# Reordering the seam between an attention stage and an expert stage, and the first splits of a layer kernel

## The chip, the cores and the metric

The kernel runs on one core of one Trainium2 chip, written by hand for its engines: TensorE (PE) multiplies matrices, VectorE (DVE) and ScalarE (ACT) work on tiles, GpSimd (POOL) does small arithmetic and indirect DMAs, SyncE (SP) issues the plain DMAs. Every engine runs its own list of instructions in the order written, and the lists meet only at semaphores: an instruction that waits holds up everything behind it on its engine. The metric is the device time of one execution in microseconds.

## The reference

One layer over x of shape 32 batches x 512 tokens x 256 channels. What is computed, cut to what matters:

```
xn  = layernorm(x)                                  # over the 256 channels
q, k, v = xn @ Wq + bq, xn @ Wk + bk, xn @ Wv + bv  # 16 heads of 16
scores  = (q k^T) * decay_mask                      # no softmax; mask 0.95^(i-j) for i >= j
o   = (scores v) @ Wo + bo
att = group norm of o over (16 channels, all 512 tokens), * gamma + beta
probs   = softmax(xn @ gate_w) over 8 experts
for each batch and expert: the 128 tokens of largest prob
y   = gelu(xn[tokens] @ w1[e]) @ w2[e] * prob       # 256 -> 1024 -> 256
out = x + att + scatter_add(y)
```

Everything is float32. The kernel splits an operand into a high and a low part, and takes a product as high x high + high x low + low x high: so each weight and each activation that enters such a product has a "hi" copy and a "lo" part that is the difference of the full value and the hi copy.

## The kernel before

**First stage: attention, a software pipeline over batches.** `one(b)` exists on every engine and is run for b = -2 to 30. In it PE works on scores and values of batch b, queries, keys and values of batch f = b + 1, the output projection of batch a = b - 1, and the transposes of l = b + 2. DVE makes the low parts (`x_split`, `a_split`), masks the scores (`masked`), takes the group norm's moments (`group_moments`, `group_averages`, `group_means`), adds the residual (`residual`), and does the gate's softmax in 19 small steps a pair of batches (`softmax`, of which an odd pass does steps 0 to 9 and the following even pass steps 10 to 18), and last in a pass masks the running states of the next batch (`states`), for which PE waits at the start of the next pass's scores. ACT makes the high parts (`x_high`, `attn_high`), moves products out of PSUM with their bias, and multiplies the projected rows by the group norm's factors (`scaled`), which POOL computes (`group_factor`). PE then transposes the scaled rows (`turn_y`), and DVE adds them to x.

**Around the start.** In pass -2 ACT writes the hi copies of the query and key weights, then normalises batch 0, then its hi part, and last the hi copy of the value weights into `vg_hi`. DVE's `split_weights` makes the low parts of the weights in the order query, key, value, output, gate, and only behind it comes `x_split(0)`. PE's first `query_key` waits for five steps of `w_split` and for both halves of x's low part. SP's load of expert 0's first weights also waits for five steps of `w_split`, as it writes over the staged weights.

**The seam.** Batch 31 has no pass of its own: behind pass 30 each engine has an epilogue written out by hand, in which batch 31's attention ends while the first tokens of the expert stage (`transposes(0)`, `high_of_x(0, i)`, `low_of_x(0, i)`, `x_sum(0, i)`, `product1(0)`, `product5(0)`, `product2(0)`) are prepared. PE's order there is: scores of 31, projection of 30, the group sums of 30, `transposes(0)`, the rest of 31's scores and values, `product1(0)`, `turn_y(30)`, `product5(0)`, `last_project` (31), `product2(0)`, and then the expert steps.

**Second stage: experts.** 64 steps of 512 gathered tokens (8 experts, 8 groups of 4 batches), each with seven products by a fast matrix scheme (`product1` to `product7`) and the down projection (`down`). The weights of the next expert are staged by SP into `s1` (w1) and `s2` (w2), and turned into hi and lo copies by ACT and POOL during the steps. ACT's first use of expert 1's w2 is `high_w2` in step 0, behind a wait for `w2_in`.

**SP's queue** at the seam: `one(30)` and `one(31)` there store one batch's rows and load the next batch's x into the single tile `res`; the store waits for `res_ready` (DVE's `residual`), and the load for the store's landing. Between the two stands the load of expert 1's w2 into `s2`, which waits for `first_lo` (POOL's split of expert 0's w2).

In the rows PE's line 1385 is `query_key`, `project` or `last_project`, 1527 `values`, 1565 the second half of `running_state`, 1608 `turn_y`, 1700 one of the seven products; DVE's 1113 is `split_weights`, 1138 `x_split`, 1131 `a_split`, 1146 `states`, 151 to 178 the softmax, 1245 `x_sum`; ACT's 813 is `attn_high`, 878 `scaled`, 966 `high_of_x`.

Of the kernel before, what the change touches and what calls it, by code (L numbers as in the profile page):

```python
# [20 lines left out]
F32 = mybir.dt.float32  # L21
# [12 lines left out]
DH = D // P  # L34
# [54 lines left out]
class Routing:  # L89
# [46 lines left out]
    def softmax_step(self, dve, pair, k, scored):  # L136
# [8 lines left out]
        if k == 0:  # L145

            wait_apart(dve, scored, 2 * pair + 2, self.passed)
        else:
            dve.wait_ge(self.soft, self.STEPS * pair + k)
        if k == 0:  # L150
# [90 lines left out]
def layer(nc, x, xn_d, out, wq, wk, wv, wo, gw, w1, w2, bvr, cst_d, vec_d):  # L241
    with ExitStack() as ctx:
# [250 lines left out]
        def _(sp):  # L493
# [42 lines left out]
            for b in range(B - 3, B):  # L536
                one(b, b % 2)

            sp.wait_ge(first_lo, 11)
            sp.dma_start(s2[:], w2_v[1]).then_inc(w2_in, 16)  # L540
            one(B, 0)
            sp.wait_ge(res_ready, 2 * B)
            sp.dma_start(out_v[B - 1], res[:]).then_inc(out_stored, 16)

# [260 lines left out]
        def _(act):  # L805
# [254 lines left out]
                projected(B - 2, h)  # L1060
            for i in range(4):
                high_of_x(0, i)
            for s in range(2):
                attn_high(B - 1, s)
            for h in range(DH):
                scaled(B - 2, h)
            copy_first(0, "A")
            high_of_x(0, 4)
            copy_first(0, "B")
# [26 lines left out]
        def _(dve):  # L1096
# [7 lines left out]

            def split_weights():
                dve.wait_ge(consts_in, 16 * 8)
                for i in range(4):
                    if i < 3:
                        dve.wait_ge(w_hi_act, i + 1)
                    else:  # L1110
                        dve.wait_ge(w_hi_pool, 1)
                    hi = vg_hi[:, :, 0:D] if i == 2 else w_hi[i][:]
                    dve.tensor_tensor(w_lo[i][:], wst[:, i], hi.bitcast(F32), ALU.subtract).then_inc(w_split, 1)
                dve.wait_ge(w_hi_pool, 2)
                dve.tensor_tensor(vg_hi[:, :, D + E:], gst_w[:], vg_hi[:, :, D:D + E].bitcast(F32),
                                  ALU.subtract).then_inc(w_split, 1)

            def masked(b, n):
# [64 lines left out]
            def one(b, par):  # L1183
# [33 lines left out]
                if has(b + 2):  # L1217
                    for h in range(DH):
                        x_split(b + 2, h)
                if has(a):  # L1220
                    for j in range(2):
                        residual(a, j, fb[j])
                if b != MID:
                    softmax(b, par)
                if has(f):
                    states(f, fp)
# [122 lines left out]
                a_split(B - 2, s)  # L1349
            masked(B - 1, 0)  # L1350
            masked(B - 1, 1)
            softmax(B - 1, 1)
            for h in range(DH):
                group_moments(B - 2, h)
            group_averages(B - 2)
# [7 lines left out]
            low_of_x(0, 1)  # L1363
            low_of_x(0, 2)
            x_sum(0, 3)
            for s in range(2):
                a_split(B - 1, s)
            for j in range(2):
# [9 lines left out]
        def _(pe):  # L1378
# [22 lines left out]
            def query_key(b, f, j):  # L1401

                h, i = j % 2, j // 2
                if b == -1 and j == 0:

                    pe.wait_ge(w_split, 5)
                if j == 0:
                    pe.wait_ge(xlo_ready, 2 * f + 2)
                if j < 2:
                    if has(b - 2):  # L1410
                        pe.wait_ge(res_ready, 2 * b - 4 + j + 1)
                else:
                    pe.wait_ge(q32_ready, 2 * f + h + 1)
                cols = slice(h * P, (h + 1) * P)
                product(fb[h][:], [p for c in range(DH) for p in
                                   three(w_hi[i][:, c, cols], w_lo[i][:, c, cols],
                                         x_hi[:, c, :], x_lo[:, c, :])]).then_inc(qk_mm, 1)
# [22 lines left out]
            def value_gate(b, f, t):  # L1440

                bank = fb[t % 2]
                if t >= 2:
                    pe.wait_ge(v_out, TT * f + t - 1)
                elif has(b - 1):
                    pe.wait_ge(o_ready, 2 * (b - 1) + t + 1)
                else:
                    pe.wait_ge(k32_ready, 2 * f + t + 1)
# [464 lines left out]
```

## Time and profile before

| What | Value |
|---|---|
| three runs | 2282.57, 2319.09 and 2320.07 us, median 2319.09 us |
| profiled execution | 2279.31 us |
| its span, first to last instruction | 2277.4 us |
| PE busy (matmuls) | 2199.7 us, 97% of the span |
| PE weight loads | 2034.8 us, 89% |
| DVE, ACT, POOL busy | 67%, 61%, 56% |
| mean granted TensorE clock | 0.993 |
| chain that ended last | PE 53%, and 1% or less for each other engine |

The profiled execution stands beside the lowest of the three runs; the two others lie 1.6% above. TensorE's granted clock has two levels here, 1.2 and 2.4 GHz, shown as 0.50 and 1.00. The span falls into the start (0 to 35 us), the attention passes (to about 850 us, some 26.5 us a pass), the seam (850 to 890 us) and the 64 expert steps (to the end, 21.3 us a step once they run evenly).

### The profile page before, as it was taken

To read this page: it belongs to the slowest core of one execution; us is meant where nothing else is said; L and a number is where in the kernel's file an instruction comes from. 1 tells how busy PE (TensorE), PEld (TensorE's weight loads), DVE (VectorE), ACT (ScalarE), POOL (GpSimd) and SP (SyncE) were. 2 spreads that over 40 slices of the span, in tenths; PEclk is the share of its full clock that TensorE was granted. 3 is DMA by queue.
4 is the path that set the end of the run, shared out by engine and by line. 5 is a ranking of instruction groups with operands and counts; after the bars stand their busy time and mean duration, and the time that the engine had idled before them with its cause. 6 is when DMAs were issued, how large, how long until landed. Compare 5 with 4: busy or idle time off the path is not lost.

```text
span 2277.4 us, 81411 instructions
## 1 busy us (share of the span) xinstructions
PE 2199.7 (97%) x34252; PEld 2034.8 (89%) x34252; DVE 1525.3 (67%) x3103; ACT 1390.5 (61%) x2553; POOL 1277.5 (56%) x2012
## 2 busy tenths in 40 slices
PE   6999999999999997999999999999999999999998
PEld 5777777777777776999999999999999999999998
DVE  3555555566666656997777776776776776776775
ACT  5555556655556654665666666666666666666664
POOL 4444444444555544764656676666666666666553
PEclk9999999999999998999999999999999999999999
DMA  3232222222222321242323333323333333332332
GB/s 123 68 95 87 86 78 78 77 88 94 87 78 78 96 74 61 57 88 44 57 45 78 64 46 72 71 46 74 69 47 76 65 47 80 61 49 48 54 50 35
DMA packets 129368, 157.72 MB, mean 69 GB/s; under 512 B 11008, under 2 KB 118656, under 8 KB 129024
## 3 DMA queue, kind: packets, MB, share of 16 engines
q0 software_dynamic: 49152, 67.14, 18.2%
q1 hardware_dynamic: 79872, 85.54, 11.8%
q8 instruction: 272, 4.46, 0.8%
q14 instruction: 72, 0.59, 0.1%
HBM read 85.53 MB, written 67.11 MB: 67 GB/s over the span
## 4 chain that ended last, share of the span: by engine, by line
PE 53%; POOL 1%; issue 0%; DVE 0%; ACT 0%; DVEq 0%; POOLq 0%
PE attn L1781 27%; PE scores L1700 17%; PE front L1700 7%; PE front L1690 2%; POOL out L720 0%; POOL out L800 0%; DVE rows L211 0%; DVE topi L207 0%; DVE top L202 0%; DVE hidden L1265 0%; DVE xs_lo L1235 0%; ACT y L951 0%; DVE rows L223 0%; POOL scatter_idx L700 0%; PE scores L232 0%
## 5 line engine op out<-in xcount | busy, mean ns | idle before, releaser
L1781 PE MATMUL attn<-w_hi,g_hi 128*128 128x256 f32 x2048 | 571.3, 279 | 0.2
L1781 PE MATMUL attn<-w_lo,g_hi 128*128 128x256 f32 x2048 | 565.5, 276 | 0.0
L1781 PE MATMUL attn<-w_hi,g_lo 128*128 128x256 f32 x2048 | 565.4, 276 | 0.0
L989 ACT ACTIVATE hidden<-hidden 128x512 f32<-128x512 f32 x384 | 235.8, 630 | 259.4 <-DVE hidden L1265 259.2
L1781 PEld LDWEIGHTS attn<-w_hi,g_hi 128*128 128x128 f32 x2048 | 384.7, 188 | 0.7 <-DVE g_lo L1276 0.4
L1781 PEld LDWEIGHTS attn<-w_lo,g_hi 128*128 128x128 f32 x2048 | 384.7, 188 | 0.0
L1781 PEld LDWEIGHTS attn<-w_hi,g_lo 128*128 128x128 f32 x2048 | 384.4, 188 | 0.0
L1700 PE MATMUL scores<-xs_hi,w_hi 128*128 128x256 f32 x1280 | 356.4, 278 | 11.1 <-DVE xs_lo L1235 8.7
L1700 PE MATMUL scores<-xs_hi,w_lo 128*128 128x256 f32 x1280 | 355.3, 278 | 0.0
L1700 PE MATMUL scores<-xs_lo,w_hi 128*128 128x256 f32 x1280 | 355.0, 277 | 0.0
L1276 DVE TENSOR_TENSOR g_lo<-hidden,g_hi 128x512 fp32r<-128x512 f32 x512 | 340.5, 684 | 9.3 <-ACT g_hi L993 6.7
L1265 DVE TENSOR_TENSOR hidden<-front,hidden 128x512 f32<-128x512 f32 x256 | 176.2, 688 | 253.6 <-PE front L1700 244.7
L710 POOL DMA_INDIRECT xg<-xn_rows,step_idx x256 | 275.6, 1077 | 100.3 <-issue 63.0
L720 POOL DMA_INDIRECT out<-y,scatter_idx x128 | 214.4, 1675 | 206.9 <-ACT y L951 177.4
L720 POOL DMA_INDIRECT out<-res,scatter_idx x124 | 206.7, 1667 | 181.5 <-ACT res L951 146.0
L1700 PEld LDWEIGHTS scores<-xs_hi,w_hi 128*128 128x128 f32 x1280 | 242.0, 189 | 13.0 <-issue 11.7
L1700 PEld LDWEIGHTS scores<-xs_lo,w_hi 128*128 128x128 f32 x1280 | 241.9, 189 | 0.0
L1700 PEld LDWEIGHTS scores<-xs_hi,w_lo 128*128 128x128 f32 x1280 | 241.9, 189 | 0.0
L1265 DVE TENSOR_TENSOR hidden<-scores,hidden 128x512 f32<-128x512 f32 x256 | 168.7, 686 | 63.2 <-PE scores L1700 63.2
L1125 DVE TENSOR_TENSOR s_sb<-scores,cst 128x1024 f32<-128x1024 f32 x128 | 149.8, 1212 | 81.8 <-PE scores L1492 81.8
L612 POOL TENSOR_TENSOR v_parity<-v_unbiased,bv_rows 128x256 f32<-128x256 f32 x128 | 92.5, 732 | 145.9 <-ACT v_unbiased L850 143.4
L993 ACT ACTIVATE g_hi<-hidden 128x512 fp32r<-128x512 f32 x256 | 161.9, 633 | 6.1
(182 smaller groups left out, 5154.8 us busy)
## 6 DMA issues: line engine op xcount, KB each, us to landing
x<-in_x SPq DMA_DIRECT2D x32, 512.0 KB, 4.6
w_stage<-in_w SPq DMA_DIRECT2D x16, 1024.0 KB
xn_rows<-xn SPq DMA_DIRECT2D x32, 512.0 KB, 3.1
res<-in_x SPq DMA_DIRECT2D x32, 512.0 KB, 3.8
out<-res SPq DMA_DIRECT2D x32, 512.0 KB
xg<-xn_rows,step_idx POOLq DMA_INDIRECT x256
out<-y,scatter_idx POOLq DMA_INDIRECT x128
out<-res,scatter_idx POOLq DMA_INDIRECT x128
```

The costliest lines, as they stand in the source:

```text
L612: pool.tensor_tensor(own, spread(vraw[:, t, 0:D]), spread(bv[:]), ALU.add).then_inc(vm_ready, 1)
L710: pool.indirect_dma_start(xg[k][:], None, xn_d, bass.IndirectOffsetOnAxis(idx[:, k:k + 1], 0)).then_inc(gathered, 16)
L720: pool.indirect_dma_start(out_rows, bass.IndirectOffsetOnAxis(sidx[:, k:k + 1], 0), y[g % 2][:, k, :], None, compute_op=ALU.add).then_inc( ...
L989: act.activation(own(q, p), src, ACT.Gelu).then_inc(g_ready, 1)
L993: act.activation(quadrant(g_hi, q, p), own(q, p), ACT.Copy).then_inc(gh_act, 1)
L1125: dve.tensor_tensor(s_sb[z][:, banks, :].rearrange("p k (g i) -> p (k g) i", i=SUB), sbk[:, banks, :].rearrange("p k (g i) -> p (k g) i", ...
L1265: dve.tensor_tensor(dst, a, b, ALU.add).then_inc(sum_ready, 1)
L1276: dve.tensor_tensor(quadrant(g_lo, q, p), own(q, p), quadrant(g_hi, q, p).bitcast(F32), ALU.subtract).then_inc(gl_ready, 1)
L1690: last = pe.transpose(tb[:, h, k * P:(k + 1) * P], xg[k][:, h * P:(h + 1) * P], ident)
L1700: last = pe.matmul(dst, w_[par][:, w, cols], x__[:, x_, :], start=first and m == 0 and i == 0, stop=i == 2, skip_group_check=True)
L1781: last = pe.matmul(yb[k % 2][:, 0:D], g_[:, m, cols], w, start=start and m == first and i == 0, stop=end, skip_group_check=True)
```

## The change

Five edits, none of which adds or takes away an arithmetic instruction:

1. `split_weights` leaves out the value weights; their low part is made by a new function, `split_value_weights`, behind `x_split(0)`. PE's first `query_key` waits for two steps of `w_split` instead of five, and the first `value_gate` waits for five.
2. On ACT `scaled(30)` moves ahead of `attn_high(31)`.
3. On DVE the second half of the pair (28, 29)'s softmax leaves pass 30, and the first half of the pair (30, 31)'s leaves its place ahead of `group_moments(30)`; both stand behind `x_sum(0, 3)`, ahead of `a_split(31)`.
4. Since the two now follow each other directly, the first step of every pair but the first also waits for the last step of the pair before.
5. On SP the load of expert 1's w2 moves behind `one(31)`: behind the store of batch 30's rows and the load of batch 31's x.

```diff
@@ softmax_step
             wait_apart(dve, scored, 2 * pair + 2, self.passed)
+            if pair:
+                dve.wait_ge(self.soft, self.STEPS * pair)
@@ sync
+            one(B, 0)
             sp.wait_ge(first_lo, 11)
             sp.dma_start(s2[:], w2_v[1]).then_inc(w2_in, 16)
-            one(B, 0)
@@ scalar
             for i in range(4):
                 high_of_x(0, i)
+            for h in range(DH):
+                scaled(B - 2, h)
             for s in range(2):
                 attn_high(B - 1, s)
-            for h in range(DH):
-                scaled(B - 2, h)
@@ vector, split_weights
-                for i in range(4):
+                for i in (0, 1, 3):
...
+            def split_value_weights():
+                dve.wait_ge(w_hi_act, 3)
+                dve.tensor_tensor(w_lo[2][:], wst[:, 2], vg_hi[:, :, 0:D].bitcast(F32),
                                   ALU.subtract).then_inc(w_split, 1)
@@ vector, one
                 if has(b + 2):
                     for h in range(DH):
                         x_split(b + 2, h)
+                if b == -2:
+                    split_value_weights()
...
-                if b != MID:
+                if b != MID and b != B - 2:
                     softmax(b, par)
@@ vector, epilogue
             masked(B - 1, 0)
             masked(B - 1, 1)
-            softmax(B - 1, 1)
             for h in range(DH):
                 group_moments(B - 2, h)
...
             x_sum(0, 3)
+            softmax(B - 2, 0)
+            softmax(B - 1, 1)
             for s in range(2):
                 a_split(B - 1, s)
@@ tensor
                 if b == -1 and j == 0:
-                    pe.wait_ge(w_split, 5)
+                    pe.wait_ge(w_split, 2)
...
             def value_gate(b, f, t):
                 bank = fb[t % 2]
+                if b == -1 and t == 0:
+                    pe.wait_ge(w_split, 5)
```

The lines of the changed kernel are shifted by a few numbers (DVE's 1138 is 1145 there, ACT's 813 is 815, 878 is 880).

DVE at the start, pass -2 (w_lo_53 to w_lo_56 are the low parts of the query, key, value and output weights), before and in the change:

```order
L1113 TENSOR_TENSOR w_lo_53<-w_stage,w_hi_50 128x512 [waits w_hi_by_act,consts_in]
L1113 TENSOR_TENSOR w_lo_54<-w_stage,w_hi_51 128x512 [waits w_hi_by_act]
L1113 TENSOR_TENSOR w_lo_55<-w_stage,vg_hi 128x512 [waits w_hi_by_act]
L1113 TENSOR_TENSOR w_lo_56<-w_stage,w_hi_52 128x512 [waits w_hi_by_pool]
L1115 TENSOR_TENSOR vg_hi<-gate_stage,vg_hi 128x2x8 [waits w_hi_by_pool]
L1138 TENSOR_TENSOR x_lo<-front,x_hi 128x512 [waits xhi_ready] x2
```

```order
L1114 TENSOR_TENSOR w_lo_53<-w_stage,w_hi_50 128x512 [waits w_hi_by_act,consts_in]
L1114 TENSOR_TENSOR w_lo_54<-w_stage,w_hi_51 128x512 [waits w_hi_by_act]
L1114 TENSOR_TENSOR w_lo_56<-w_stage,w_hi_52 128x512 [waits w_hi_by_pool]
L1117 TENSOR_TENSOR vg_hi<-gate_stage,vg_hi 128x2x8 [waits w_hi_by_pool]
L1145 TENSOR_TENSOR x_lo<-front,x_hi 128x512 [waits xhi_ready] x2
L1122 TENSOR_TENSOR w_lo_55<-w_stage,vg_hi 128x512 [waits w_hi_by_act]
```

The value weights' part (w_lo_55) has gone from third place to last, behind x's low part.

ACT in the epilogue of the attention stage (hidden_100 and hidden_98 are copies of the first and fifth product, a_hi batch 31's high part, o_80 batch 30's projected rows), before and in the change:

```order
L966 ACTIVATE xs_hi<-x_sums 128x512 [waits x_sum_ready]
L813 ACTIVATE a_hi<-attn 128x8x64 [waits av_done] x2
L878 ACTIVATE o_80<-o_80,gn_b,gn_s 128x512 [waits gn_ready] x2
L971 ACTIVATE hidden_100<-scores 128x512 [waits first_product_mm]
L978 ACTIVATE hidden_98<-scores 128x1024 [waits fifth_product_mm]
```

```order
L968 ACTIVATE xs_hi<-x_sums 128x512 [waits x_sum_ready]
L880 ACTIVATE o_80<-o_80,gn_b,gn_s 128x512 [waits gn_ready] x2
L815 ACTIVATE a_hi<-attn 128x8x64 [waits av_done] x2
L973 ACTIVATE hidden_100<-scores 128x512 [waits first_product_mm]
L980 ACTIVATE hidden_98<-scores 128x1024 [waits fifth_product_mm]
```

The scaling of batch 30's rows now stands ahead of the wait for batch 31's values (av_done).

DVE in the same epilogue of the changed kernel, from the last x sum on; before, the softmax rows stood one pass earlier and ahead of the group moments, and a_lo followed x_sums directly:

```order
L1254 TENSOR_TENSOR x_sums<-front,x_sums 128x256 [waits x_sum_ready]
L170 SCALAR_TENSOR_TENSOR softmax_q<-softmax_q,softmax_r 128x64 [waits softmax_step] x4
L180 TENSOR_TENSOR gate_scores<-softmax_q,softmax_red 128x4x16 [waits softmax_step]
L153 TENSOR_REDUCE softmax_red<-gate_scores 128x8 [waits softmax_step,scored]
L170 SCALAR_TENSOR_TENSOR softmax_q<-softmax_q,softmax_r 128x64 [waits softmax_step] x2
L1138 TENSOR_TENSOR a_lo<-attn,a_hi 128x8x64 [waits ahi_ready] x2
```

Nineteen softmax steps now stand between the last x sum and batch 31's low part.

## Rows read from the trace of the kernel before

**Rows 1.** The page, section 1: busy us (share), x instructions.

```profile
PE 2199.7 (97%) x34252; PEld 2034.8 (89%) x34252; DVE 1525.3 (67%) x3103; ACT 1390.5 (61%) x2553; POOL 1277.5 (56%) x2012
```

**Rows 2.** Waits of PE, whole span: total us, times, longest us.

```profile
PE scores L1492 <- DVE state L1146: 8.9, 16, 2.3
```

**Rows 3.** Timeline of PE, start: start us, us, what, idle before and releaser.

```profile
19.31 0.77 PE L1385 MATMUL front<-x_hi,w_hi 128*128 128x512 f32 x1 [3.97 <-DVE x_lo L1138]
...
22.43 0.41 PE L1385 MATMUL front<-x_lo,w_hi 128*128 128x512 f32 x1
```

**Rows 4.** Timeline of ACT, start.

```profile
15.44 0.60 ACT L873 ACTIVATE x_hi<-front 128x512 fp32r<-128x512 f32 x1 [0.26 <-PE front L1398]
```

**Rows 5.** Timeline of DVE, start.

```profile
16.59 0.69 DVE L1113 TENSOR_TENSOR w_lo<-w_stage,vg_hi 128x512 fp32r<-128x512 f32 x1 [4.41 <-ACT vg_hi L942]
...
17.88 1.28 DVE L1138 TENSOR_TENSOR x_lo<-front,x_hi 128x512 fp32r<-128x512 f32 x2
```

**Rows 6.** Timeline of PE, end of the attention stage.

```profile
869.96 1.65 PE L1527 MATMUL attn<-s_sb,v_parity 64*32 64x64 f32 x126 [1.27 <-issue]
874.26 0.93 PE L1527 MATMUL attn<-s_sb,v_parity 64*32 64x64 f32 x44 [2.65 <-issue]
...
880.91 1.94 PE L1608 MATMUL front<-cst,o 128*128 128x128 f32 x8 [2.86 <-issue]
882.50 0.56 PE L1700 MATMUL scores<-xs_hi,w_hi 128*128 128x256 f32 x1
...
885.21 0.63 PE L1385 MATMUL attn<-a_hi,w_hi 128*128 128x512 f32 x1
...
888.36 0.28 PE L1700 MATMUL front<-xs_hi,w_hi 128*128 128x256 f32 x1
```

**Rows 7.** Timeline of ACT, same stretch and the first expert step.

```profile
871.07 0.63 ACT L966 ACTIVATE xs_hi<-x_sums 128x512 fp32r<-128x512 f32 x1 [3.21 <-DVE x_sums L1245]
878.33 1.08 ACT L813 ACTIVATE a_hi<-attn 128x512 fp32r<-128x512 f32 x2 [6.62 <-remote]
879.30 1.51 ACT L878 ACTIVATE o<-o,gn_b,gn_s 128x512 f32<-128x512 f32 x2
...
903.10 0.73 ACT L1004 ACTIVATE w_hi<-w_stage 128x256 fp32r<-128x256 f32 x2
```

**Rows 8.** Timeline of POOL: the last of batch 30's group factors.

```profile
870.31 0.20 POOL L595 TENSOR_TENSOR gn_b<-vec,gn_m 128x2 f32<-128x2 f32 x1
```

**Rows 9.** Timeline of DVE, pass 30 and the epilogue.

```profile
850.46 0.99 DVE L168 SCALAR_TENSOR_TENSOR softmax_q<-softmax_q,softmax_r 128x64 f32<-128x64 f32 x4
...
855.15 0.62 DVE L1146 TENSOR_TENSOR state<-scores,cst 128x448 f32<-128x448 f32 x1 [2.46 <-PE scores L1565]
...
860.41 0.21 DVE L151 TENSOR_REDUCE softmax_red<-gate_scores 128x8 f32<-128x64 f32 x1
...
862.75 0.69 DVE L1152 BATCH_NORM_STATS2 o_stats<-o 128x6 f32<-128x512 f32 x1
863.73 0.69 DVE L1152 BATCH_NORM_STATS2 o_stats<-o 128x6 f32<-128x512 f32 x1 [0.29 <-ACT o L856]
...
872.82 0.41 DVE L1245 TENSOR_TENSOR x_sums<-front,x_sums 128x256 f32<-128x256 f32 x1
878.96 1.29 DVE L1131 TENSOR_TENSOR a_lo<-attn,a_hi 128x512 fp32r<-128x512 f32 x2 [5.73 <-ACT a_hi L813]
```

**Rows 10.** Timeline of SP's DMA issues: w2 of expert 1, then batch 31's x.

```profile
871.90 0.37 SPq L540 DMA_DIRECT2D w_stage<-in_w  x1
...
886.62 0.37 SPq L529 DMA_DIRECT2D res<-in_x  x1
```

**Rows 11.** Stretches: us, busy of PE, PEld, DVE, ACT, POOL, PEclk, DMA share, GB/s.

```profile
874.00:876.00 2.00, 1.74 (x48) 1.57 (x49) 0.00 (x0) 0.00 (x0) 1.57 (x2) 0.50 1.05 366
885.00:890.00 5.00, 4.94 (x26) 4.13 (x25) 0.73 (x2) 2.80 (x4) 0.00 (x0) 0.90 0.59 184
```

**Rows 12.** The page, section 3: the queue of instructions: packets, MB, share of 16 engines.

```profile
q8 instruction: 272, 4.46, 0.8%
```

More of the change, by code:

```diff
@@ L1111, in split_weights @@
                         dve.wait_ge(w_hi_pool, 1)
-                    hi = vg_hi[:, :, 0:D] if i == 2 else w_hi[i][:]
-                    dve.tensor_tensor(w_lo[i][:], wst[:, i], hi.bitcast(F32), ALU.subtract).then_inc(w_split, 1)
+                    dve.tensor_tensor(w_lo[i][:], wst[:, i], w_hi[i][:].bitcast(F32),
+                                      ALU.subtract).then_inc(w_split, 1)
                 dve.wait_ge(w_hi_pool, 2)
                 dve.tensor_tensor(vg_hi[:, :, D + E:], gst_w[:], vg_hi[:, :, D:D + E].bitcast(F32),
+                                  ALU.subtract).then_inc(w_split, 1)
+            def split_value_weights():
+                dve.wait_ge(w_hi_act, 3)
+                dve.tensor_tensor(w_lo[2][:], wst[:, 2], vg_hi[:, :, 0:D].bitcast(F32),
                                   ALU.subtract).then_inc(w_split, 1)
```

## The prediction, made before the changed kernel ran

> **What bounds the kernel now.** I read the page first: PE's matmuls are busy for 2199.7 of 2277.4 us [rows 1], so only time in which PE stands idle, or runs at the lower clock, can be won or lost. Then the waits of PE, and then the timelines of the two places that the change touches. At the start PE's first projection begins at 19.31 us after 3.97 us of idle time that DVE's low part of x ended, and its matmuls get faster only at 22.43 [rows 3]. At the seam PE stands three times: 1.27, 2.65 and 2.86 us, all put down to "issue" [rows 6]. The third, ahead of the transposes at 880.91, is in truth a wait on ACT: batch 30's rows were scaled from 879.30 for 1.51 us, to 880.81 [rows 7], and PE's transposes need them. ACT could have scaled them from 871.70, when its last x copy ended, for POOL's last factor was done at 870.51 [rows 8]; but it stood in front of batch 31's high part for 6.62 us first. PE's clock is low meanwhile: 0.50 at 874 to 876 us, and still over part of 885 to 890 [rows 11].
>
> **Edit 1, x's low part ahead of the value weights.** The second half of x's high part ends at 15.44 + 0.60 = 16.04 [rows 4]. DVE is then free: it stood idle for 4.41 us before 16.59, waiting for the value weights' high copy [rows 5], and in the change the output weights' and gate's parts fall into that hole. One half of the low part takes 1.28 / 2 = 0.64 to 0.69 us, so x is split at 16.04 + 0.04 + 0.69 = 16.77 instead of 17.88 + 1.28 = 19.16; PE begins 0.15 us later in both, 2.39 us earlier than now. The value weights' part follows at once and ends at about 17.5; its first user is the value product: covered by the 24 projection matmuls ahead of it, the first seven of which alone take 3.1 us [rows 3]. DVE's next statistics and SP's load of the first w1 (which waits for all five splits) also come earlier, not later. Nothing later is bound to an absolute time, so the gain stays. Its size hangs on the clock: now the fast matmuls come 22.43 - 19.31 = 3.1 us after the start. With the same lag the gain is 2.39. If the clock rose at 22.43 all the same, 2.39 us more would run at half speed: gain 1.2. I take 2.39, the nearer row being the start itself; ends 1.2 and 2.9 (a rise half a microsecond sooner).
>
> **Edit 2, batch 30 scaled first.** ACT scales from 871.70 to 873.2. PE finishes its first product at 880.91 - 2.86 = 878.05 [rows 6] and goes on with the transposes at once: 2.86 us. What then follows on PE, in order: eight transposes (to 882.50, 1.59 us), the fifth product (882.50 to 885.21, 2.71 us), batch 31's projection (885.21 to 888.36, 3.15 us), the second product [rows 6]. Here the clock matters again. PE restarted at 880.91, and with a granted clock of 0.90 over the 5 us from 885 [rows 11] the low level lasted to 886.0, so 5.1 us. From 874.26 PE would now run without a break; with the same lag the clock is up at 879.4. Then the transposes end at 879.6, the fifth product takes half, 1.36 us, to 881.0, and the projection, which lost 0.4 of its 3.15 us to the low clock, takes 2.75, to 883.7. Against 888.36 that is 4.6 us. The ends: if the clock rises at 886.0 all the same, the projection starts at 878.05 + 1.59 + 2.71 = 882.35 at the low level, where it takes 5.5 us; 3.65 of them pass until 886.0, the other 1.85 take 0.9, and the second product starts at 886.9: gain 1.4. With the lag of the start, 3.1 us, the projection would have to wait for batch 31's low part (880.25 as now) and end at 883.0: gain 5.4. I take 4.6, as the lag is that of the same place.
>
> **Edit 3, the softmax.** Nineteen steps go behind the last x sum, which ends at 872.82 + 0.41 = 873.23 [rows 9]. Ten took 862.75 - 860.41 = 2.34 us, so nineteen take 4.45, to 877.7, and batch 31's low part, queued behind them, still waits for ACT's high part (from 878.33 now, 0.6 us a half [rows 7]): covered, with 1.2 us to spare. If the high part comes earlier, the low part starts at 877.7 and ends at 879.0; PE wants it at 881.0. So moving the steps there costs nothing. What their leaving wins: ahead of the group moments nothing, since the second moment waits for ACT until 863.73 anyway; in pass 30 nothing either, because the state mask waited until 855.15 for PE's own matmuls, 2.46 us after the last step [rows 9]. If PE were quicker there, the mask could start at 850.6, up to 4.5 us earlier, as DVE would be free; that is the upper end, not the value.
>
> **Edit 4, the second wait** at the first step of the 14 pairs that stay in a pass. Behind that step in an odd pass stands the state mask, for which PE waits 16 times, 8.9 us in all [rows 2], so a cost there would be paid in full. The awaited step was done most of a pass earlier; I take 0. No row shows such a satisfied wait; the upper bound is one softmax step, 0.21 us [rows 9], in 14 passes: 2.9 us. Below 0 it can't be, since a wait only adds.
>
> **Edit 5, w2's load.** 1 MB now issued at 871.90 moves behind batch 31's x, issued at 886.62 now [rows 10] and some 2 us sooner in the change. Issued at about 885 it has until ACT's first use, 903.10 now [rows 7] and about 898.5 then: 13 us for 1 MB, which at the 366 GB/s seen [rows 11] takes 3 us and, shared with x's half megabyte, under 6. Covered; without cover ACT's queue, with batch 31's scaling behind that copy, would wait. Leaving 872 to 878 it makes room for the gather there; I count no gain, since the stalls of PE before it are of another kind. They start at 868.69 and 871.61, the first 3.2 us before the load's issue and the second 0.3 us before; that is the argument for instruction supply, of which the page has 272 packets of 16 KB [rows 12]. The Trainium skill, "Runtime: NRT & Kernel Launch", section Instruction fetch mechanics, says that each engine's instructions are refilled in 16 KiB blocks and that the cost of crossing a block is mostly hidden. The packet size agrees with the rows; "hidden" would leave the load as the cause of the second stall, and by it the sum below would be 2.65 us larger.
>
> **The sum.** 2.39 + 4.6 + 0 + 0 + 0 = 7.0 us off the profiled execution's 2279.31: 2272.3, so 2272. That execution stands beside the lowest of the three runs (2282.57), 39.8 us under the median of 2319.09; the runs lie at two levels, and nothing in the change touches what parts them. At the upper level the same sum gives 2312. Of the four executions shown two lie at each level, so each has a chance of about one half; I give the lower, at which the trace is.
>
> **The rivals.**
> - *The clock does not follow*, 0.15: 1.2 + 1.4 = 2.6 us, 2276.7. For it: a stretch of low clock that outlasts its cause is seen at 880 to 886. Against: at both places PE runs denser than now.
> - *The moved load was the cause of the 2.65 us stall*, 0.12: 7.0 + 2.65 us, 2269.7. For it: the DMA engines are full at 874 to 876 [rows 11] and ACT saw batch 31's values only at 878.33 though PE's last values row ends at 875.19. Against: the stall began before the load was issued. (It is what the rule of the page named above would come to.)
> - *The state mask was bound by the softmax* after all, if pass 30's matmuls are not slow next time, 0.08: 4.5 us more, 2267.8.
> - *Hidden anyway*, 0.07: PE's 2.86 us are a lack of instructions as "issue" says, the start's gain is eaten later: 2279.
> - *Slower*, 0.08: w2's load, together with batch 31's x, now falls on PE's second product and step 0 at about 885 to 891, and starves PE's instruction supply there: two stalls like those of 1.27 and 2.65 us [rows 6], and the low clock behind them, which lasted from 874.26 to 886.0, with 8.9 us of work in it at half speed, so 4.4 us lost: 8.3 us against the 7.0, 2280.6. It decides if a block of instructions has to come in between 885 and 891; matmuls of 256 and 512 columns use few instructions a microsecond, which speaks against it. That DMAs of all queues share the same 16 engines and interleave, as the Trainium skill says ("Trainium Kernel Development and Optimization", Key Constraints), is why a later load is not a free one; the trace's share of 1.05 agrees [rows 11].
>
> **Numbers.** The forecast has 0.50. At the lower level the cases reach from 2267 to 2281, with 0.14% between the profiled execution and the lowest run on top; at the upper level 2307 to 2321. The range must hold both levels for 8 in 10: 2266 to 2317 leaves out the two slow ends of the upper level and the tail of the fastest case. A measurement of this kernel tells about 2% from no change; none of the cases moves it by that much. Slower by over 2%: 0.02. Faster by over 2%: 0.06, nearly all of it a median at the lower level set against one at the upper. Within 2%: 0.92.
>
> **What would show it.** Start: PE's first projection at about 16.9 us, with less than 2 us of idle time before it, and the value weights' split behind x's. Seam: the transposes directly behind the first product with no idle time over 0.3 us, ACT's scaling ahead of its high part, and the clock back before the projection of batch 31; the distance from the stall's end (874.26 now) to the second product 9.5 us instead of 14.1. DVE: the low part of batch 31 not later than PE's fifth product. Wrong would be: PE waiting for that low part; a state-mask wait above 0.56 us a time in the even passes; ACT standing before w2's first copy in step 0; new idle time of PE between 885 and 900 us.

## The result, and the profile after

The changed kernel takes 2274.38 us in the median of six runs (2271.0 to 2322.4), the kernel before 2301.73 us in the six runs beside it (2282.57 to 2322.86). Runs of either kernel lie at two levels some 45 us apart, which part only in the expert steps (1387.5 to 1390.8 us from the second product to the end, or 1434.7 to 1435.9), so ratios and totals go by the lower runs and timelines up to there by any, and it is chance that the median of 2274.38 is made of lower runs. The ratio is 0.9958, 95% interval 0.9939 to 0.9976; run once more on another chip it was 0.996 (0.9935 to 0.9985). So the change wins about 0.4%, 9 to 10 us. The forecast was 7.0 us off the profiled execution; that one went from 2279.31 to 2271.0 us, 8.3 us. The size is near, but it is made of other parts than the prediction said, and the nearness is luck.

The page of the changed kernel, busy time, and its waits of PE (us in total, times, longest), answering to [rows 1, 2]:

```profile
PE 2195.2 (97%) x34252; PEld 2031.4 (90%) x34252; DVE 1525.9 (67%) x3103; ACT 1389.4 (61%) x2553; POOL 1274.6 (56%) x2012
```

```profile
PE attn L1540 <- issue: 14.0, 20, 2.7
...
PE scores L1505 <- DVE state L1153: 7.8, 16, 1.0
PE scores L1578 <- issue: 5.8, 11, 1.6
```

The state wait's longest is now 1.0 and was 2.3 us [rows 2]; the other fifteen come to 6.8 against 6.6.

**The start.** Timelines of PE, ACT and SP (start, us, what, idle before and releaser), answering to [rows 3]:

```profile
16.53 0.76 PE L1395 MATMUL front<-x_hi,w_hi 128*128 128x512 f32 x1 [1.56 <-DVE x_lo L1145]
...
19.64 0.40 PE L1395 MATMUL front<-x_lo,w_hi 128*128 128x512 f32 x1
...
27.95 0.63 PE L1480 MATMUL front<-cst,k 128*128 128x128 f32 x4 [0.95 <-ACT v_unbiased L852]
```

```profile
26.93 0.60 ACT L868 ACTIVATE xn<-x,ln_m,ln_r 128x256 f32<-128x256 f32 x1 [0.97 <-DMA xn_rows<-xn]
```

```profile
17.01 0.37 SPq L497 DMA_DIRECT2D w_stage<-in_w  x1
17.42 0.47 SPq L510 DMA_DIRECT2D w_stage<-in_w  x1
19.46 0.37 SPq L519 DMA_DIRECT2D xn_rows<-xn  x1
```

PE's idle time fell from 3.97 to 1.56 us, 2.41, and its clock rose 3.11 us after the start, as before. Yet pass 0 begins at 34.88 us and began at 35.60: only 0.72 is left. SP's two 1 MB loads of expert 0's weights, which wait for the splits, now come 2 us ahead of the store of batch 0's normalized rows; the store lands late, ACT's normalization of batch 1 waits 0.97 us for it, and PE 0.95 us behind ACT.

**The seam.** Timelines of PE and ACT, answering to [rows 6, 7]:

```profile
872.93 0.94 PE L1540 MATMUL attn<-s_sb,v_parity 64*32 64x64 f32 x45 [2.68 <-issue]
...
876.46 1.04 PE L1621 MATMUL front<-cst,o 128*128 128x128 f32 x8
877.25 0.36 PE L1713 MATMUL scores<-xs_hi,w_hi 128*128 128x256 f32 x1
...
881.49 0.28 PE L1713 MATMUL front<-xs_hi,w_hi 128*128 128x256 f32 x1
```

```profile
870.28 1.50 ACT L880 ACTIVATE o<-o,gn_b,gn_s 128x512 f32<-128x512 f32 x2
874.22 1.08 ACT L815 ACTIVATE a_hi<-attn 128x512 fp32r<-128x512 f32 x2 [2.43 <-PE attn L1540]
```

From the values' restart to the second product it is 8.56 us and was 14.10 [rows 6]; the transposes follow the first product at once, as forecast. And from pass 30's start to the values' restart it is 44.9 us and was 49.9, where the prediction had put nothing. The rest is scatter: from pass 0 to pass 30 the changed kernel's execution takes 4.35 us more, from the second product to the end 1.5 us less. With 0.72 us at the start and 10.50 at the seam that makes the 8.4 us between the two spans.

### The profile page after: what moved, and what is told of

It reads as the page before. It is cut to its first block, busy times and chain, and to the rows that moved or that the text cites. A ratio compares the mean times of both kernels' runs of the same rounds, so it can differ in the third digit from the quotient of the medians.

```text
span 2269.0 us, 81427 instructions
## 1 busy us (share of the span) xinstructions
PE 2195.2 (97%) x34252; PEld 2031.4 (90%) x34252; DVE 1525.9 (67%) x3103; ACT 1389.4 (61%) x2553; POOL 1274.6 (56%) x2012
## 4 chain that ended last, share of the span: by engine, by line
PE 54%; POOL 1%; issue 0%; DVE 0%; ACT 0%; DVEq 0%; POOLq 0%
PE attn L1794 27%; PE scores L1713 17%; PE front L1713 7%; PE front L1703 2%; POOL out L722 0%; POOL out L802 0%; DVE rows L213 0%; DVE topi L209 0%; DVE top L204 0%; DVE hidden L1274 0%; DVE xs_lo L1244 0%; ACT y L953 0%; DVE rows L225 0%; POOL scatter_idx L702 0%; PE scores L234 0%
```

## The experiments

The first four run one edit each; the next runs take one away. "Seam" is the time from PE's first matmul of pass 30 (its query and key products) to the second product.

**Edit 1 alone.**

> The kernel before with edit 1 alone (x's low part split ahead of the value weights). My theory: PE's first projection starts at 16.5 us instead of 19.31, but by the start of pass 0's first product (35.60 us in the kernel before) only 0.7 us of it is left, because the two 1 MB loads of expert 0 are now issued 2 us instead of 4 us ahead of the store of batch 0's normalized rows, the store lands late, ACT's next normalization waits for it about 1 us and PE behind that, and the clock falls once more at 30 us; the whole time moves by -0.7 us, plus or minus about 3 us from PE's pauses marked issue in the passes, which one more instruction on PE shifts. Rival (the prediction's): the gain stays, pass 0 starts at 33.2 and the time falls by 2.4 us.

```diff
-                for i in range(4):
+                for i in (0, 1, 3):
...
+                if b == -2:
+                    split_value_weights()
```

PE starts at 16.51 us, pass 0 at 33.94, 1.66 us earlier than in the kernel before: between the two expectations. The clock rose 5.6 us after the start here, not 3.1. So PE was late itself, and ACT's normalization of batch 1 began at 27.02 us directly behind ACT's copy of a value product (26.66 us, 0.40 long): no wait for the store shows, and none of PE behind it. The whole: 2275.1 to 2278.6 us in four runs, seam 56.7 us. (The ratios of edits 1, 2 and 3 to the kernel before are wide, from 0.973 to 1.003, and edit 5 has none, so the traces have to carry the verdicts.)

**Edit 2 alone.**

> The kernel before with edit 2 alone (batch 30's scaling ahead of batch 31's high part on ACT). My theory: PE's idle 2.86 us ahead of the transposes of batch 30 falls under 0.3 us, the clock is back 5 us earlier, and the stretch from PE's restart of the values (874.26 in the kernel before) to the second product takes 8.6 to 9.5 us instead of 14.1: 4.6 to 5.5 us off the whole. The stretch from batch 31's scores to the values' restart stays at 18.2 us. Rival: PE lacked instructions there, as issue says: 0 to 1 us. Rival two: DVE's nineteen softmax steps, which in the kernel before ran earlier, are no part of it, so the low part may be ready even sooner and the gain is the same as in the whole change.

```diff
+            for h in range(DH):
+                scaled(B - 2, h)
             for s in range(2):
                 attn_high(B - 1, s)
```

Restart to second product: 8.73 us, as my theory had it. But the runs with edit 2 left out show the same stretch short too (below), so this does not show the edit's worth. The whole, 2283.1 to 2286.6 us in three runs, gives no sign of 4.6 us: with edit 5 alone it is 2283.8 and 2284.4. And a surprise: PE waits 7.28 us for the state of pass 30.

**Edits 3 and 4 alone.**

> The kernel before with edits 3 and 4 alone (the softmax steps of batches 30 and 31 behind the last x sum; the second wait on each pair's first step). My theory now: the state mask of pass 30 runs directly behind DVE's residual, so pass 30 to batch 31's scores takes 29.4 instead of 31.7 us (2.2 us), and with the shorter pause the low clock behind it (856 to 862 us) goes, another 2.7 us: about 5 us off the whole. Rival (the prediction's): PE's own slow matmuls in pass 30 held the mask and not DVE, so nothing is won there: 0. A cost of edit 4 would show as longer waits of PE for the state mask than 0.56 us a time in the passes; I expect none.

```diff
+            if pair:
+                dve.wait_ge(self.soft, self.STEPS * pair)
...
-                if b != MID:
+                if b != MID and b != B - 2:
...
+            softmax(B - 2, 0)
+            softmax(B - 1, 1)
             for s in range(2):
                 a_split(B - 1, s)
```

Pass 30 to batch 31's scores: 28.63 us. The state's wait is 1.24 us, and the scores run at full clock behind it. The seam is 54.15 us, though edit 2 is absent. The whole, 2278.5 to 2284.3 us in three runs, scatters too much to show the 5 us expected.

**Edit 5 alone.**

> The kernel before with edit 5 alone (the second w2 load behind batch 31's x). My theory: no change of the time (0, plus or minus 2 us of scatter): PE's pauses of 1.27 and 2.65 us in batch 31's values are a lack of instructions and stay when the load is gone from there. Rival: the load starves the second of them, which then falls under 1 us, and 2.65 us are won.

```diff
+            one(B, 0)
             sp.wait_ge(first_lo, 11)
             sp.dma_start(s2[:], w2_v[1]).then_inc(w2_in, 16)
-            one(B, 0)
```

Timeline of PE with the load moved to 892.52 us:

```profile
879.38 1.58 PE L1527 MATMUL attn<-s_sb,v_parity 64*32 64x64 f32 x126 [1.69 <-issue]
883.06 0.94 PE L1527 MATMUL attn<-s_sb,v_parity 64*32 64x64 f32 x44 [2.10 <-issue]
```

The two pauses come to 3.79 us; over the four executions with the load in its old place the mean is 3.79, over eight with it moved 3.83. The load has nothing to do with them. Here too the state of pass 30 was late, by 6.61 us.

**Without edit 1; without edit 3.**

> The changed kernel without edit 1 (x's split order, waits and start as before; edits 2 to 5 stay). My theory: the first projection starts at 18.9 to 19.3 us again, pass 0 at 35.1 to 36.6; the seam is as in the changed kernel (pass 30's start to the second product 53.5 to 54.5 us); the whole time is 1 to 2.5 us above the changed kernel's. Rival: edit 1 is worth about 7 us, as its own run suggests against the other single edits (2278 against 2284 us), by something that is not at the start, such as the shift of PE's instructions by one place; then this kernel is 6 to 8 us above the changed one.

> The changed kernel without edit 3 (the softmax steps of batches 30 and 31 where they were; edits 1, 2, 4 and 5 stay). My theory: DVE's steps on two operands in SBUF stand still while POOL runs its three subtractions of the second weights' low parts (from 29.7 to 33.4 us after pass 30's start). If batch 30's steps are still running at 29.2 us, one of them takes 4.3 us and PE waits 6 to 7.5 us for the state; if they end before it, PE waits 2.3 to 2.5 us; against 1.0 with edit 3. The whole time is 3 to 9 us above the changed kernel's. Rival (the prediction's): the steps cost nothing there, the state's wait is 1.0 and the time that of the changed kernel.

Without edit 1 there is one run to compare (2274.7 us, 1.7 above the changed kernel's mean), so its total settles little, and leaves the rival of some 7 us unlikely but not excluded; its start is that of the kernel before (18.73 and 35.46 us) and its seam that of the changed one (54.92). Without edit 3 the seam is 62.33 us, and the ratio to the kernel before 0.9993 (0.9977 to 1.0008): hardly anything of the change is left. Its timelines of DVE, POOL and PE in pass 30:

```profile
855.09 5.01 DVE L170 SCALAR_TENSOR_TENSOR softmax_q<-softmax_q,softmax_r 128x64 f32<-128x64 f32 x4
...
861.26 0.62 DVE L1153 TENSOR_TENSOR state<-scores,cst 128x448 f32<-128x448 f32 x1
```

```profile
855.79 3.70 POOL L639 TENSOR_TENSOR w_lo<-w_stage,w_hi 128x512 fp32r<-128x512 f32 x3
```

```profile
862.13 1.16 PE L1504 MATMUL scores<-q_parity,k 32*64 32x128 f32 x32 [7.23 <-DVE state L1153]
```

Four softmax steps, 0.99 us in [rows 9], take 5.01 here. One of them lasts 4.24 us, to 859.58, and POOL's three subtractions of the second weights' low parts end at 859.49. Compare the changed kernel, where residual and mask stand there alone:

```profile
855.75 0.69 DVE L1179 TENSOR_TENSOR res<-front,res 128x512 f32<-128x512 f32 x1 [0.16 <-PE front L1621]
856.57 0.62 DVE L1153 TENSOR_TENSOR state<-scores,cst 128x448 f32<-128x448 f32 x1
```

What goes with a caught step is PE's pause in batch 30's values, which makes DVE's residual late. Pass 30 in the executions that left POOL's order as it was (a star: with edit 3):

| Kernel | PE's pause, us | longest softmax step | wait for the state | seam |
|---|---|---|---|---|
| before | 0.89 | 0.23 | 2.32 | 63.99 |
| edit 1 | 1.17 | 0.23 | 2.42 | 56.66 |
| edit 5 | 1.78 | 4.27 | 6.61 | 61.35 |
| without 3 | 2.08 | 4.24 | 7.23 | 62.33 |
| edit 2 | 2.11 | 4.29 | 7.28 | 62.04 |
| changed, twice* | 1.80, 1.06 | | 0.99, 1.09 | 53.49, 52.21 |
| edits 3, 4* | 2.06 | | 1.24 | 54.15 |
| without 1* | 2.06 | | 1.23 | 54.92 |
| without 2* | 1.06 | | 1.10 | 52.29 |
| store first, twice* | 1.80, 1.33 | | 0.99, 1.02 | 54.29, 52.69 |

In the kernel before, and in no other of these executions, PE's own matmuls came slowly in pass 30, with four more pauses. The last of them:

```profile
853.39 0.32 PE L1565 MATMUL scores<-v_parity,k_natural 64*32 64x32 f32 x3 [0.41 <-issue]
```

It ended at 853.71 us, 1.44 ahead of the mask (855.15 in [rows 9]); what held the mask last there isn't settled.

The means of the seam are 61.3 us in five executions without edit 3 and 53.4 us in seven with it: 7.8 us. Of these 4.1 are the wait (5.17 against 1.09); 1.9 lie between batch 31's scores and the values' restart (17.8 against 15.8), where the clock is low behind the wait; 1.0 is the share of the late hand-over in the kernel before, to which the runs on edit 2 come back; 0.8 lies ahead of the wait, where PE's pauses scatter. So edit 3 is worth 6.0 us in the mean: 3.5 against the two executions in which no step was caught (the kernel before and edit 1), 7.7 against the three in which one was. Stretches of 6 us from batch 31's scores on, first without edit 3, then in the changed kernel (columns as in [rows 11]; PEclk is the third number from the end):

```profile
862.13:868.13 6.00, 6.00 (x76) 4.67 (x76) 4.62 (x11) 0.69 (x1) 0.00 (x0) 0.63 0.08 25
```

```profile
857.45:863.45 6.00, 5.83 (x188) 4.73 (x188) 4.96 (x9) 1.38 (x2) 4.00 (x4) 1.00 0.63 198
```

After a wait of 7.23 us PE gets through 76 matmuls in 6 us, after one of 1.0 through 188.

**POOL's subtractions, moved back and forth.** Is it POOL that holds DVE up, or late instructions or transfers? From the second of these runs on the traces alone are read, and the totals are not compared. In the kernel before:

> The kernel before, with POOL's four subtractions of the second weights' low parts moved behind its second gather (and so the second w2 load later, too). If POOL's subtractions hold up DVE's softmax steps: no step in pass 30 lasts over 0.4 us, PE waits at most 2.5 us for the state of pass 30, and the whole is 0 to 5 us under the kernel before. If it is a lack of instructions for DVE, or the gather's transfers: a step of about 4.3 us can still occur, at about one execution in two, and the time is the kernel before's.

> The kernel before, with POOL's first three subtractions of the second weights' low parts moved ahead of its first gather, so that they run from 26.5 to 30.2 us after pass 30's start, across DVE's softmax steps, and not from 29.7. If they hold up DVE's steps on two operands in SBUF: one softmax step lasts 3.0 to 3.9 us and ends within 0.2 us of POOL's third subtraction, and PE waits 5 to 6.5 us for the state of pass 30. If they have nothing to do with it: no step over 0.4 us at that place, and a wait of 2.3 us (or the 4.3 us step of other runs, at 29.2 us as there).

```diff
             gather_of(0)
-            for i in range(3):
-                first_low_w2(i)
             group_factor(B - 2)
-            first_low_w2(3)
             pool.wait_ge(xn_stored, 16 * B)
             gather_of(1)
+            for i in range(4):
+                first_low_w2(i)
```

Moved back, the longest step was 0.23 us and the wait 2.42, but PE's pause was 1.60 us and the steps ended just ahead of the critical time: inconclusive; the ratio is 0.9994 (0.9972 to 1.0015). Moved forward, ahead of the first gather, the wait was 5.57 us as forecast, but not by one step of 3 to 4 us: three steps took 1.16 to 1.19 us each, one beside each subtraction. So the mechanism was made certain to be met, with twelve small writes on DVE ahead of the steps:

> The kernel before with twelve small writes to a scratch tile (some 0.2 us each) put on DVE ahead of batch 30's softmax steps in pass 30, so that the steps always fall across the time at which POOL starts its three subtractions (29.7 us after pass 30's start). If the subtractions hold DVE up: one of DVE's small instructions lasts until the third subtraction ends at 33.4 us, 3.5 to 4.4 us, and PE waits 7 to 9 us for the state. If not: no small instruction over 0.5 us, the steps end at 31 to 33 us, and PE waits 4.5 to 6 us.

> The same twelve writes on DVE, and POOL's four subtractions moved behind its second gather. If the subtractions hold DVE up: no small instruction over 0.5 us in pass 30, DVE's chain is as long as its parts, and PE waits 4.5 to 6 us for the state, 2.5 to 4 less than with the subtractions in place. If the 4.3 us come from instructions or transfers that arrive late there: they stay, and the wait is 7 to 9 us here too.

```diff
+                if b == B - 2:
+                    for i in range(12):
+                        dve.wait_ge(delay, i)
+                        dve.memset(route.t[:], 0.0).then_inc(delay, 1)
```

With POOL's subtractions in their place, timelines of DVE, POOL and PE:

```profile
859.99 4.93 DVE L168 SCALAR_TENSOR_TENSOR softmax_q<-softmax_q,softmax_r 128x64 f32<-128x64 f32 x4
```

```profile
860.36 3.69 POOL L638 TENSOR_TENSOR w_lo<-w_stage,w_hi 128x512 fp32r<-128x512 f32 x3
```

```profile
866.95 2.02 PE L1498 MATMUL scores<-q_parity,k 32*64 32x128 f32 x64 [8.66 <-DVE state L1147]
```

With them moved behind the second gather, DVE and PE:

```profile
863.05 1.00 DVE L168 SCALAR_TENSOR_TENSOR softmax_q<-softmax_q,softmax_r 128x64 f32<-128x64 f32 x4
```

```profile
866.08 1.33 PE L1497 MATMUL scores<-q_parity,k 32*64 32x128 f32 x34 [4.73 <-DVE state L1146]
```

8.66 against 4.73 us, 4.93 against 1.00 for the same four steps: POOL's subtractions hold DVE's steps up. Is the mask that edit 3 leaves there held up as well?

> The changed kernel with POOL's first three subtractions moved ahead of its first gather, across DVE's residual and state mask of pass 30, where the kernel before had its softmax steps. If what DVE runs there now (residual and mask, with one operand in PSUM) is not held up by POOL: each lasts 0.6 to 0.7 us and PE waits 0.9 to 1.3 us for the state, as in the changed kernel. Rival: whatever DVE runs beside POOL's subtractions is held up; a residual or the mask lasts over 1 us and PE waits over 2 us.

```diff
+            for i in range(3):
+                first_low_w2(i)
             gather_of(0)
-            for i in range(3):
-                first_low_w2(i)
```

Its DVE, POOL and PE:

```profile
864.03 0.62 DVE L1153 TENSOR_TENSOR state<-scores,cst 128x448 f32<-128x448 f32 x1 [0.66 <-PE scores L1578]
```

```profile
863.65 3.77 POOL L639 TENSOR_TENSOR w_lo<-w_stage,w_hi 128x512 fp32r<-128x512 f32 x3 [2.30 <-ACT w_hi L893]
```

```profile
864.92 1.20 PE L1505 MATMUL scores<-q_parity,k 32*64 32x128 f32 x64 [1.02 <-DVE state L1153]
```

It is not: the mask runs in 0.62 us in the midst of the subtractions. (The seam is 56.5 us, as PE waits 3.06 us for the gather that now comes behind them.) The Trainium skill, "SBUF — State Buffer", section "SBUF: two separate sides", says that DVE and GpSimd share one pair of ports as an exclusive lock, which a DVE operation with two SBUF inputs takes against a GpSimd operation that reads SBUF, and that the later one blocks. By that rule the steps (both operands in SBUF) are held up and the mask (one in PSUM) is not, and in that the rows agree. That the later one blocks they don't show: by the trace's starts the caught step begins 0.37 to 0.50 us ahead of POOL's first subtraction in all four executions with one, and still waits for all three. With the subtractions moved forward the first caught step begins 0.27 us behind POOL's first, and each step waits for one. Two operands in SBUF are not the whole condition either: one of the three steps held there has a single tensor operand (1.16 us, 0.20 alone).

**Without edit 2.**

> The changed kernel without edit 2 (batch 31's high part ahead of batch 30's scaling on ACT again). My theory: the 2.86 us wait of the kernel before came from a hand-over of batch 31's values to ACT that was 3 us late in that one execution and in none of the others; with the hand-over in time ACT's scaling ends as PE's first product ends, and the transposes wait less than 0.4 us. So from the values' restart to the second product 8.6 to 9.6 us, against 8.6 in the changed kernel, and the whole time within 1 us of the changed kernel's. Rival (the prediction's): 2.9 us of wait before the transposes, and 4.6 us on the whole.

The diff is that of edit 2, taken back. PE and ACT:

```profile
869.40 0.94 PE L1540 MATMUL attn<-s_sb,v_parity 64*32 64x64 f32 x45 [2.04 <-issue]
...
873.00 1.09 PE L1621 MATMUL front<-cst,o 128*128 128x128 f32 x8
```

```profile
870.38 1.08 ACT L815 ACTIVATE a_hi<-attn 128x512 fp32r<-128x512 f32 x2 [3.79 <-PE attn L1540]
871.35 1.51 ACT L880 ACTIVATE o<-o,gn_b,gn_s 128x512 f32<-128x512 f32 x2
```

ACT takes the high part 0.04 us after PE's last values; its scaling ends at 872.86, just before PE's first product does, and the transposes follow without a gap. Restart to second product: 8.63 us, against 8.56 and 8.29 in the changed kernel. Edit 2 is worth 0 to 0.3 us; the totals, 2269.6 and 2278.1 us, can't tell. In the kernel before ACT began at 878.33, 3.1 us after PE's last values at 875.19 [rows 6, 7]; in the sixteen other executions it was 0.03 to 0.36 us, those with w2's load in its old place included. The wait of 2.86 us is no pause like the other two marked issue in [rows 6]: it lies at another place of PE's list (last section). What was late in that one execution isn't settled.

**The start's loads behind the store, and the changed kernel again.**

> The changed kernel, with the two 1 MB loads of expert 0 issued behind the store of batch 0's normalized rows and the load of batch 2's x, no longer ahead of them. My theory: ACT's normalization of batch 1 no longer waits for that store, PE's wait of 0.95 us at 27 us goes, the clock does not fall at 30 us, and pass 0 starts at 33.2 us or a little sooner instead of 34.9: about 1.5 us off the whole. Rival: PE's wait comes from elsewhere (ACT's values, the clock): pass 0 starts at 34 to 35 us, no gain.

> The changed kernel once more, beside the kernel before on this chip, to see which of its numbers stay. The seam (pass 30's start to the second product) should take 53.5 to 55 us again, with 1.0 to 1.25 us of waiting for the state; pass 0 should start at 34.5 to 35.2 us; the time of passes 0 to 30 may differ by several us from the first execution's, since PE's pauses at every 256th instruction differ by execution. Ratio to the kernel before: 0.995 to 0.998. Rival: the single profile was lucky, and the ratio is 1.

> The changed kernel with expert 0's loads behind the first store, beside the changed kernel itself on the same chip. My theory: 1.0 to 1.5 us less than the changed kernel (0.9995 of it), all of it gone by the start of pass 0 (33.4 instead of 34.9 us); whether the totals show that is open, since single executions of one kernel differ by 3 us. Rival: the later loads cost elsewhere, and it is no faster.

```diff
-            sp.wait_ge(w_split, 5)
-            load_w1(0)
-            sp.dma_start(s2[:], w2_v[0]).then_inc(w2_in, 16)
...
+                    if l == 0:
+                        sp.wait_ge(w_split, 5)
+                        load_w1(0)
+                        sp.dma_start(s2[:], w2_v[0]).then_inc(w2_in, 16)
```

ACT and PE with the store first:

```profile
26.48 0.59 ACT L868 ACTIVATE xn<-x,ln_m,ln_r 128x256 f32<-128x256 f32 x1
```

```profile
27.50 0.63 PE L1480 MATMUL front<-cst,k 128*128 128x128 f32 x4
...
33.40 0.50 PE L1395 MATMUL front<-x_hi,w_hi 128*128 128x512 f32 x1
```

Both waits are gone, and pass 0 starts at 33.40 and 33.42 us in the two executions. Over nine executions without edit 1 it starts at 35.83 us in the mean, over six with edit 1 at 34.76, where the normalization of batch 1 never began before 26.9. So edit 1 gives 1.1 us, and 2.4 with the loads out of the store's way. The mean hides two cases. Where the clock rose within 4.3 us of PE's start, pass 0 starts at 35.1 us with edit 1 (four executions, each with a wait for the store) and at 35.5 without (six): 0.4 us. Where it rose later, PE was late enough for the store: 34.1 us with edit 1 (two) and 36.5 without (three), the 2.4 forecast. In the totals the gain of the later loads does not show: ratios to the kernel before of 0.9975 (0.9956 to 0.9993) and 0.9958 (0.9936 to 0.9981), beside 0.996 for the changed kernel; on the same chip the means are 2271.5 and 2271.9 us. It is no slower, and not shown to be faster. The changed kernel's second execution had pass 0 at 34.17 and a seam of 52.21 us, both a little under what was expected.

## Why the prediction was right and wrong

Three terms of the sum failed: edit 1 measured 1.1 us and not 2.39, edit 2 some 0.2 and not 4.6, and edit 3, put at 0, 6.0.

- **What a measurement tells.** The result is within 2%, to which 0.92 was given. But 2% was taken for what can't be told from no change, and that premise failed: the ratio of 0.9958 has an interval of 0.0037, and the forecast sum of 7.0 us, 0.3%, was itself at the edge of what it resolves.
- **Edit 1, +2.39.** PE's idle time at the start fell by 2.41 and the clock's lag was 3.1 us, as worked out. The step "nothing later is bound to an absolute time" failed: the store behind SP's loads set the next wait, and 1.1 us stayed in the mean, just under the lower end of 1.2. The lag of the clock is no constant either: 3.0 to 6.1 us over the executions.
- **Edit 2, +4.6.** The mechanism on ACT is as described, and the transposes do follow at once; the clock followed too, and the second product comes 8.56 us behind the restart, where 9.5 was forecast. The term was mis-sized: the 2.86 us wait and the low clock behind it came from a hand-over that was 3.1 us late in one execution. It measures 0 to 0.3 us.
- **Edit 3, 0.** The step that failed is "in pass 30 nothing either". It rested on one execution, in which PE's own matmuls came slowly there; in the others they did not. Even in that one they ended 1.44 us ahead of the mask. The last step ended 28.3 us after the pass's start, only 0.9 us ahead of the point (29.2) at which steps were caught in other executions. The rival "state mask bound by the softmax", at 0.08, named the place, the condition and 4.5 us, and with edit 1 alone it is seen as told: the mask runs directly behind the last step, and PE waits 2.42 us. The runs show 4.1 us of wait and 1.9 of clock, 6.0 in all, the larger part of the wait by POOL's subtractions, a mechanism that the prediction did not have.
- **Edit 4, 0.** As forecast: fifteen waits for the state outside pass 30 come to 6.8 us against 6.6.
- **Edit 5, 0.** As forecast, and the rival that made the load the cause of the 2.65 us pause falls: the pauses are the same without it. So does the slower rival; behind the second product PE has the same three short waits as before, 0.77, 0.74 and 0.49 us against 0.77, 0.75 and 0.47.
- **The sum.** 7.0 us foretold, 8.3 in the profiled executions; by parts 2.4 + 4.6 + 0 became 1.1 + 0.2 + 6.0, in all 7.3, inside the ratio's interval (5.5 to 13.9 us). That this is near 7.0 is luck, as two errors offset each other; of the 8.3, 5.5 are the hand-over that was late in the one execution, and the passes add a few us of scatter of either sign.

## What to carry to other kernels

A wait in one profile is a sample: ask whether the late work behind it would be late again, and profile the kernel before a second time before a term is built on a single hand-over. Look at what runs beside a chain on a shared path, not only at who waits for whom: small steps on two SBUF operands were safe by less than a microsecond from a run of POOL's operations. And when something moves earlier, every DMA that it releases moves earlier too, ahead of stores that others wait for.

## What the runs showed of the hardware

- One DVE step of 0.23 us lasted 4.16 to 4.29 us beside three POOL subtractions in a row, until the last ended, and three steps 1.16 to 1.19 us each, one beside each subtraction, where the first of them began behind POOL's first; why the cases differ isn't settled. A mask with one operand in PSUM ran beside them in 0.62 us.
- Of PE's waits of over 0.3 us in the passes 23 of 38 are marked issue in the kernel before. Counted over PE's weight loads, matmuls and semaphore waits, all 23 lie at the same two neighbouring places (194 and 195) of every 256, as do those of the other sixteen executions and the pauses marked issue in batch 31's values; the 2.86 us wait lies at 55. The 23 come to 13.4 us, and to 14.1, 17.7 and 19.7 in executions of the same PE list with other edits. One packet of instructions is 16.4 KB [rows 12]. The Trainium skill, "Runtime: NRT & Kernel Launch", section Instruction fetch mechanics, calls the cost of crossing a 16 KiB block mostly hidden. If these pauses are that crossing, as their period and the packet's size suggest and no run shows, it isn't hidden in these stretches of small matmuls: up to 2.7 us at a time.
